# A four-batch transformer layer: weight halves and a function table earlier, the last router logits in one bank, half of the column one-hots on ScalarE, a unit matrix after the first gather

## What was changed

The first weight's split (Wk) stands ahead of the transposed x in the list of steps, instead of between its third and fourth quarter. ScalarE runs one Exp on a single column before it waits for the constants. In the last batch the transposes of x2 go to the `pair` banks, which rotate by three, instead of `misc`; the four tiles' logits go to one bank side by side, and VectorE copies them once, 256 columns, instead of four times 64. Of each part's four one-hot columns VectorE makes two; ScalarE makes the other two as relu(id - id * (j - col)^2), a square to PSUM and a relu from it. In the expert phase the unit matrix is made after the first expert's two gathers and not ahead of them.

```diff
@@ -236,7 +236,7 @@
     def put(pos, kind, n, i=0):
         at.append((pos + shift(kind, n, i), len(at), (kind, n, i)))
 
-    for i, pos in enumerate((-34.0, -33.0, -18.0, -8.5)):
+    for i, pos in enumerate((-180.0, -33.0, -18.0, -8.5)):
         put(pos, "w", i)
     for b in range(B):
         a0, a3 = slot_start(unit(b, 0, 0)), slot_start(unit(b, 0, NC_ - 1))
...
@@ -321,14 +321,16 @@
 KQ = {s: n for n, s in enumerate(s for s in STEPS if s[0] in "kq")}
 
 MISC = {s: n for n, s in enumerate(s for s in STEPS if s[0] in
-        ("turn", "denom", "k", "q", "xT", "v", "x2T", "lg", "places", "suffix", "slot") and (s[0] != "slot" or s[2] == 0))}
+        ("turn", "denom", "k", "q", "xT", "v", "x2T", "lg", "places", "suffix", "slot") and
+        (s[0] != "slot" or s[2] == 0) and (s[1] + 1 < B or not (s[0] == "x2T" or s[0] == "lg" and s[2])))}
 MISC_ORDER = list(MISC)
 
 TMP = {s: n for n, s in enumerate(s for s in STEPS if s[0] in ("xT", "k", "q", "x2T"))}
 TMP_ORDER = list(TMP)
 
 PAIR_USES = [use for s in STEPS for use in
-             ([s + (0,), s + (1,)] if s[0] in "ST" else [s + (0,)] if s[0] in ("projA", "back") else [])]
+             ([s + (0,), s + (1,)] if s[0] in "ST" else
+              [s + (0,)] if s[0] in ("projA", "back") or s[:2] == ("x2T", B - 1) else [])]
 PAIR = {use: n for n, use in enumerate(PAIR_USES)}
 PAIRS = 3
 
...
@@ -548,13 +557,16 @@
                 return place_read, n + 1
             if kind == "slot":
                 return slot_read, 1
-            return {"xT": xt_scaled, "v": v_ready, "x2T": x2t_copied, "lg": logit_copied, "suffix": suffix_copied}[kind], n * NC_ + i + 1
+            return {"xT": xt_scaled, "v": v_ready, "x2T": x2t_copied, "lg": logit_copied, "suffix": suffix_copied}[kind], (
+                n * NC_ + (1 if kind == "lg" and n == B - 1 else i + 1))
 
         def tmp_release(use):
 
             kind, n, i = use
             if kind == "xT":
                 return xt_lo, n * NC_ + i + 1
+            if kind == "x2T" and n == B - 1:
+                return logits_made, i + 1
             if kind == "x2T":
                 return misc_filled, MISC["lg", n, i] + 1
             return part_lo, KQ[kind, n, i] + 1
...
@@ -571,6 +583,8 @@
                 return s_read, n * 6 + i * 2 + h + 1
             if kind == "T":
                 return exped, n * 6 + i * 2 + h + 1
+            if kind == "x2T":
+                return x2t_copied, n * NC_ + i + 1
             if kind == "projA":
                 return proj_read, n * 2 + i + 1
             return back_read, seen(n)
...
@@ -714,6 +728,7 @@
             pool.memset(max_cols[:, :, :], 0.0)
             pool.memset(least[:, :, :], MASKED_BIAS / SCALE)
             pool.iota(ids_all[:, :], [[P, B * NT]], base=1, channel_multiplier=1, allow_small_or_imprecise_dtypes=True)
+            pool.iota(minus_ids[:, :], [[-P, NT]], base=-1 - (B - 1) * S, channel_multiplier=-1, allow_small_or_imprecise_dtypes=True)
             pool.iota(counting[:, :], [[1, P]], base=0, channel_multiplier=0, allow_small_or_imprecise_dtypes=True)
             pool.iota(col2e[:, :], [[2, E]], base=1, channel_multiplier=0,
                       allow_small_or_imprecise_dtypes=True)
...
@@ -977,18 +992,20 @@
                     last = nc.tensor.matmul(bank[:, :], tri[:, :], vals[n % 2][:, i, :], start=(i == NT - 1), stop=True)
                     last.then_inc(misc_filled, 1)
                 elif kind == "x2T":
-                    bank = take_misc(step)
+                    bank = take_misc(step) if n + 1 < B else take_pair("x2T", n, i)[:, 0, :]
                     pe.wait_ge(normed[2], n + 1)
-                    transposed(bank, [x1[n % 2][:, i, c * P:(c + 1) * P] for c in range(NC_)]).then_inc(misc_filled, 1)
+                    last = transposed(bank, [x1[n % 2][:, i, c * P:(c + 1) * P] for c in range(NC_)])
+                    last.then_inc(misc_filled if n + 1 < B else x2t_turned, 1)
                 elif kind == "lg":
-                    bank = take_misc(step)
+                    lo, ends = (0, True) if n + 1 < B else (i * E, i == NT - 1)
+                    bank = misc if n + 1 == B and i else take_misc(step)
                     if n == 0 and i == 0:
                         pe.wait_ge(consts_loaded, 16 * 3)
                     pe.wait_ge(x2t_copied, n * NT + i + 1)
                     turned = tmp[TMP["x2T", n, i] % 2]
                     for c in range(NC_):
-                        last = nc.tensor.matmul(bank[:, 0:E], turned[:, c * P:(c + 1) * P], wr_sb[:, c, :], start=(c == 0), stop=(c == NC_ - 1))
-                    last.then_inc(misc_filled, 1)
+                        last = nc.tensor.matmul(bank[:, lo:lo + E], turned[:, c * P:(c + 1) * P], wr_sb[:, c, :], start=(c == 0), stop=(c == NC_ - 1))
+                    last.then_inc(misc_filled if ends else logits_made, 1)
                 elif kind == "places":
                     bank = take_misc(step)
                     pe.wait_ge(chosen_ready, n + 1)
...
@@ -1003,6 +1020,7 @@
                 elif kind == "slot":
                     bank = misc if i else take_misc(step)
                     pe.wait_ge(matched, i + 1)
+                    pe.wait_ge(matched_too, i + 1)
                     rows, cols = one_hots(i)
                     for k in range(CHOICES):
                         last = nc.tensor.matmul(bank[:, 0:P], rows[:, k, :], cols[:, k, :], start=(i == 0 and k == 0),
...
@@ -1015,6 +1033,9 @@
 
         @block.scalar
         def _(act):
+            act.wait_ge(pool_ready, 1)
+            act.activation(first[:, :], zeros[:, 0:1], ACT.Exp)
+
             act.wait_ge(pool_ready, 3)
 
             def do(kind, n, i):
...
@@ -1095,9 +1116,27 @@
                         act.wait_ge(tail_ready, n * NC_)
                     act.activation(suffix[:, i, :], misc[:, :], ACT.Copy).then_inc(suffix_copied, 1)
                 elif kind == "x2T":
-                    wait_misc(act, step)
+                    if n + 1 < B:
+                        wait_misc(act, step)
+                    else:
+                        act.wait_ge(x2t_turned, i + 1)
                     wait_tmp(act, step)
-                    act.activation(tmp[TMP[step] % 2][:, :], misc[:, :], ACT.Copy).then_inc(x2t_copied, 1)
+                    act.activation(tmp[TMP[step] % 2][:, :], misc[:, :] if n + 1 < B else pair_of("x2T", n, i)[:, 0, :],
+                                   ACT.Copy).then_inc(x2t_copied, 1)
+                elif kind == "slot":
+                    if i == 0:
+                        act.wait_ge(cols_known, 1)
+                    rows, cols = one_hots(i)
+                    t, before = i * CHOICES // TOPK, i * CHOICES % TOPK
+                    away = [p2[:, 2 * (i % 2) + m, 0:P] for m in range(CHOICES // 2)]
+                    for m in range(CHOICES // 2):
+                        j = before + 2 * m + 1
+                        act.activation(away[m], counting[:, :], ACT.Square, bias=col8[:, t, j:j + 1], scale=-1.0).then_inc(squared, 1)
+                    for m in range(CHOICES // 2):
+                        act.wait_ge(squared, i * (CHOICES // 2) + m + 1)
+                        last = act.activation(cols[:, 2 * m + 1, :], away[m], ACT.Relu, bias=ids_all[:, n * NT + t:n * NT + t + 1],
+                                              scale=minus_ids[:, t:t + 1])
+                    last.then_inc(matched_too, 1)
                 elif kind == "logits":
                     act.wait_ge(logits_ready, n + 1)
                     if n:
...
@@ -1248,10 +1287,14 @@
                 elif kind == "norm2":
                     normalize(2, n + 1, x1[n % 2])
                 elif kind == "lg":
-                    wait_misc(dve, step)
+                    if n + 1 < B or i == NT - 1:
+                        wait_misc(dve, ("lg", n, i if n + 1 < B else 0))
                     if n and i == 0:
                         wait_misc(dve, ("places", n - 1, 0))
-                    dve.tensor_copy(logit[:, i, :], misc[:, 0:E]).then_inc(logit_copied, 1)
+                    if n + 1 < B:
+                        dve.tensor_copy(logit[:, i, :], misc[:, 0:E]).then_inc(logit_copied, 1)
+                    elif i == NT - 1:
+                        dve.tensor_copy(logit[:, :, :].rearrange("p t e -> p (t e)"), misc[:, 0:NT * E]).then_inc(logit_copied, 1)
                 elif kind == "logits":
                     dve.drain()
                     for t in range(NT):
...
@@ -1310,14 +1353,14 @@
                     dve.tensor_scalar(row8[:, :, :], row8[:, :, :], WHOLE, WHOLE, ALU.add, ALU.subtract)
                     dve.drain()
                     dve.scalar_tensor_tensor(out=col8[:, :, :], in0=row8[:, :, :], scalar=-float(P), in1=key8[:, :, :],
-                                             op0=ALU.mult, op1=ALU.add)
+                                             op0=ALU.mult, op1=ALU.add).then_inc(cols_known, 1)
                     dve.drain()
                 elif kind == "slot":
```

(21 more changed lines are left out.)

## The program it belongs to

```python
# x: (4, 512, 512) f32; 16 heads of 32; 64 experts, top 8, capacity 256
def block(x, ctx):
    x = layernorm(x + mhsa(layernorm(x) * g + b; Wq, bq, Wk, bk, Wv, bv, Wo, bo, causal))
    x = layernorm(x + mha(q=x, k=ctx, v=ctx, causal with bias -10000))
    logits = x.reshape(-1, 512) @ router_weight            # (2048, 64)
    topw, topi = top_k(softmax(logits), 8); topw /= sum(topw)
    # each expert takes its tokens in order of token, at most 256 of them
    xe[e, pos] = x[token]
    ye = (silu(xe @ gate_proj) * (xe @ up_proj)) @ down_proj   # 512 -> 192 -> 512
    x = layernorm(x + sum of topw * ye over the 8 experts of a token)
    return x
```

## Baseline

| what | value |
|---|---|
| median of 3 runs | 1373.68 us (1371.27 to 1373.79) |
| the profiled execution | 1368.33 us, span 1366.5 us |
| TensorE, VectorE, ScalarE, GpSimd busy | 86%, 71%, 55%, 56% of the span |
| TensorE from 40 to 60 us | busy 19.15 us of 20 |
| TensorE in the two slices from 752 to 820 us | 4 and 4 tenths busy, granted clock 5 and 6 tenths |
| last x2T transposes, each tile (line 837) | 1.12 us, the first starts at 764.04 us |
| last logits, each tile (line 990) | 1.97 us |
| VectorE's first and last part of the one-hots (lines 1318, 1322) | start at 790.00 and 801.43 us |
| last product of one-hots (line 1008) | starts at 803.19 us, 1.16 us |
| experts' unit matrix on GpSimd (lines 1451, 1453) | starts at 805.73 us, the first gather at 806.81 us |

### One profiled run, no edit

The page is one execution under the profiler, slowest core; times in us unless marked ns, Lnnn a source line. Parts: engine busy times, 40 slices in busy tenths (PEclk is TensorE's granted clock), DMA queues, the critical chain, the costliest instruction groups (busy, mean ns, idle before and its releaser), DMA issues. The chain is left out here.

```text
span 1366.5 us, 27307 instructions
## 1 busy us (share of the span) xinstructions
PE 1176.5 (86%) x10800; PEld 917.2 (67%) x10800; DVE 964.1 (71%) x1602; ACT 750.4 (55%) x1110; POOL 760.4 (56%) x767
## 2 busy tenths in 40 slices
PE   3988899899988989988887449999999999999940
PEld 2755566566655656746554349998999999999940
DVE  5566646887577884588864367888788787888825
ACT  3344444555335454354454117777778777787833
POOL 4023014263142773358567644787788887888735
PEclk9999899999999999999999569999999999999975
DMA  9514101031020301041410129999999999999777
GB/s 279 190 63 140 46 1 63 2 124 63 2 97 2 111 15 63 32 159 33 117 67 2 62 74 289 301 300 296 290 302 300 301 295 293 302 298 271 142 154 276
DMA packets 94605, 212.40 MB, mean 155 GB/s; under 512 B 16912, under 2 KB 28432, under 8 KB 92176
## 3 DMA queue, kind: packets, MB, share of 16 engines
q1 hardware_dynamic: 62736, 139.29, 30.4%
q0 software_dynamic: 31744, 71.37, 22.2%
HBM read 153.82 MB, written 56.80 MB: 154 GB/s over the span
## 5 line engine op out<-in xcount | busy, mean ns | idle before, releaser
L773 POOL TENSOR_SCALAR_AFFINE_SELECT p<-p 128x256 f32<-128x256 f32 x256 | 126.1, 512 | 319.4 <-ACT p L1068 316.5
L1469 POOL DMA_INDIRECT residual_sum<-y,slots x128 | 254.9, 1992 | 81.8 <-ACT y L1598 58.1
L1167 DVE TENSOR_REDUCE neg_max<-pair 128x2 f32<-128x1024 f32 (+3 forms) x256 | 195.4, 817 | 44.3 <-PE pair L903 43.1
L1510 PE MATMUL ps_gu<-exT_hi,gu_hi 128*128 128x256 f32 x768 | 223.0, 290 | 0.0
L1510 PE MATMUL ps_gu<-exT_hi,gu_lo 128*128 128x256 f32 x768 | 218.1, 284 | 0.0
L1510 PE MATMUL ps_gu<-exT_lo,gu_hi 128*128 128x256 f32 x768 | 217.9, 284 | 0.0
L1068 ACT ACTIVATE p<-pair 128x1024 f32<-128x1024 f32 (+1 forms) x192 | 158.7, 879 | 87.6 <-PE pair L925 86.1
L1461 POOL DMA_INDIRECT xe<-x_and_gates,slots x128 | 139.0, 1086 | 39.1 <-issue 21.2
L1510 PEld LDWEIGHTS ps_gu<-exT_hi,gu_hi 128*128 128x128 f32 x768 | 148.7, 194 | 0.0
L1510 PEld LDWEIGHTS ps_gu<-exT_lo,gu_hi 128*128 128x128 f32 x768 | 147.8, 192 | 0.0
L1510 PEld LDWEIGHTS ps_gu<-exT_hi,gu_lo 128*128 128x128 f32 x768 | 147.5, 192 | 0.0
(11 more groups left out here) (251 smaller groups left out, 2844.6 us busy)
## 6 DMA issues: line engine op xcount, KB each, us to landing
gu<-in_gate_up SPq DMA_DIRECT2D x16, 768.0 KB, 8.8
w_hi_vo<-wv_wo_halves SPq DMA_DIRECT2D x7, 1024.0 KB, 4.8
w_lo_vo<-wv_wo_halves SPq DMA_DIRECT2D x7, 1024.0 KB, 7.3
late_w_hi_k<-in_gate_up SPq DMA_DIRECT2D x8, 768.0 KB, 8.5
late_w_lo_k<-in_gate_up SPq DMA_DIRECT2D x8, 768.0 KB
late_w_hi_q<-in_gate_up SPq DMA_DIRECT2D x8, 768.0 KB, 8.6
late_w_lo_q<-in_gate_up SPq DMA_DIRECT2D x8, 768.0 KB, 8.7
late_w_hi_vo<-in_gate_up SPq DMA_DIRECT2D x8, 768.0 KB, 8.8
```

Source lines behind the costliest of these rows:

```text
L773: last = pool.affine_select(out=corner, in_=corner, compare_op=ALU.is_ge, fill=0.0, base=0, pattern=[[0, 2], [1, P]], channel_multiplier=-1)
L1167: last = dve.tensor_reduce(neg_max[n % 2][:, qi, heads(h)], pair_of("S", n, i, h)[:, :, at:at + width], AX.X, ALU.max, negate=True)
L1469: pool.indirect_dma_start(acc[e % 2], bass.IndirectOffsetOnAxis(ap=slots[:, e, t:t + 1], axis=0), y[e % 2][:, t, :], None, compute_op=ALU. ...
L1510: last = nc.tensor.matmul(dst, s, m, start=(n == 0), stop=(n == len(ops) - 1))
```

## Measured

The kernel now needs 0.74% less time.

In the first comparison the changed kernel took 1362.95 us (median of 4 runs, 1361.61 to 1364.58) against 1373.74 us for the kernel before: ratio 0.9926, 95% interval 0.9909 to 0.9943. In a second, longer one it took 1364.61 us (12 runs) against 1371.20 us (23 runs): ratio 0.9949, interval 0.9927 to 0.9971. It is faster by 0.5 to 0.7%, that is by 7 to 11 us; single runs of one kernel lie some 13 us apart, so that the sizes of the parts are read from marks in the traces. The profiled executions need care too: that of before took 1368.33 us, 5 us under its median, and that of the changed kernel 1364.58 us, so their spans, 1366.5 and 1362.7 us, differ by 3.8 us only.

The account below looks back on a forecast made before the run. From 40 us TensorE was taken as nearly always busy, at the phases' border a chain over four engines as setting the time; 3.5 + 4 + 2 + 2 = 11.5 us less gave 1362 us, range 1356 to 1368.5.

Parts of the forecast that it names:

- start: Kernel start: ScalarE's table load and Wk's high half go into waiting time, Wq's halves follow earlier; 3.5 us less.
- last logits: Last batch's transposes and logits, 16.0 us: free banks and one copy make TensorE's 12.4 us of work continuous; 4 us less.
- one-hots: Eight one-hot parts before the expert phase: ScalarE sets the pace at 1.35 us instead of 1.63; about 2 us less.
- both, at the opening: Last logits and one-hots together, before the expert phase: 6 us of gain, said to just fit the loaded table's limit.
- opening to first expert product: Expert phase: first gather goes out 0.7 us earlier, second may take 1 us instead of 2.40; 2 us less.
- The step after it: At the start, Wq's high half about 3.2 us earlier; VectorE starts Wq's low half at about 24 instead of 27.68 us.
- the loaded table: Before the expert phase: load issued at 794.36 us, 2 to 3 us to land, allows at most 7 to 8 us gain.
- Clock in the logits: Last logits: more than the 4 us gain if the clock rises.
- The forecast slower end: One-hots: square or relu in another table, 16 switches at 1.28 us add 20 us, about 1384 us; chance of slower 0.04.

## Review

### Why the prediction came out close, and the step of it that failed

Forecast were 1362 us as the sum of four terms: 3.5 us at the start, 4 at the last logits, 2 at the one-hots, 2 at the opening of the expert phase (its first instruction). Measured were 1362.95 us and a gain of 10.8 us in one comparison, and of 6.6 us in a longer one. The terms as the traces have them; "border" is the stretch from the last batch's first transpose to the opening:

| term | forecast | the part by itself | arrived |
|---|---|---|---|
| start | 3.5 us | 4.4 us (Wq's low half) | 4.6 us at the first attention output |
| last logits | 4 us | 5.3 us (16.27 to 10.95) | |
| one-hots | 2 us | 2.2 us (14.42 to 12.24) | |
| both, at the opening | 6 us | 7.5 us | 3.1 us (border 41.66 to 38.57) |
| opening to first expert product | 2 us | 1.4 us (13.46 to 12.02) | 1.4 us |

The last logits are counted from the first transpose to the end of the last copy, the one-hots from the columns' numbers being ready to the end of the last product. The sum of what arrived at these marks is 9.1 us, inside the intervals of both comparisons (7.8 to 12.5 and 4.0 to 10.0 us). That the first comparison stands within 1 us of the forecast is in part luck: the two terms at the border together brought half of what was counted, and the start 1.1 us more.

**The main cause of the gain is two independent stretches in which the chain had waits that other engines could fill: 4.6 us at the start and 3.1 us at the border.** With the start put back alone the first attention output came at 86.56 instead of 82.32 us, and the kernel was faster than the one before by only 0.1% (-1.2 to 4.1 us). With logits and one-hots put back the border took 41.67 instead of 38.57 us, and the kernel was faster by 0.2% (-0.4 to 6.2 us).

**Start: the mechanism right, its size too small.** That the table load (1.28 us) and Wk's high half (1.91 us) would fall into ScalarE's waiting time is what the trace shows, at 0.79 and 11.08 us. The step after it was off: Wq's high half came 2.5 us earlier (21.39 instead of 23.88 us) and not 3.2. But its low half on VectorE, which came behind Wk's low half and a piece of x before, now followed at once and started 4.36 us earlier, at 23.32 instead of 27.68 us, where about 3.7 was forecast.

**Logits and one-hots: each part right, their sum at the opening wrong.** Each part became shorter by a little more than forecast; ScalarE set the pace of the one-hots with 1.35 us a part, as estimated. The step that failed was that the loaded table is what else the border waits for, and that it allows 7 to 8 us of gain. The table did come last, by about 0.5 us (product done at 793.53, sum begun at 794.01 us when the load landed), but a harder bound stood behind it. The expert phase opened 8.16 us after the end of GpSimd's last scatter in all four traces in which that was later than the last slot: 791.03 to 799.19 in the changed kernel, 788.56 to 796.72 when it ran again, 792.06 to 800.22 with the start put back, 789.17 to 797.33 with VectorE making all one-hots. Where it was not, the opening came 0.27 to 0.28 us after the last slot. In the kernel before:

```profile
792.25 0.97 POOL L803 DMA_INDIRECT token_table<-ids_all,slot  x1 [0.30 <-issue]
...
805.13 0.29 DVE L1333 SCALAR_TENSOR_TENSOR slots<-slot_ids,pad_ids 128x128 int32<-128x128 f32 x1
805.70 0.10 POOL L1450 MEMSET fpower<- 128x4 f32 x1 [12.47 <-POOLq L368]
```

The scatters ended at 793.22, so the bound was 801.38 against an opening at 805.70: only 4.3 us were to be had, less 1.2 us by which the scatters now end later after the first transpose (30.4 instead of 29.2 us). That is the 3.1 us. The 1.2 us are in the scatters themselves: the last 24 of them took 25.3 us in sum instead of 24.1, as the one-hots are now made beside seven of them instead of three, and four of the seven take 1.06 to 1.54 us instead of 0.97. With eight scatters left out (their tokens missing) the gap vanished and the border took 34.14 us. The load of the table goes out 1.14 to 1.15 us after the last scatter in these four traces and moved with the scatters in that run, so the runs don't tell whether the 8.16 us belong to GpSimd's end or to this load; the row of the opening names GpSimd's own queue (8.16 <-POOLq).

So the parts do not add. With the logits put back alone the border took 0.9 us longer, with the one-hots put back alone no longer (38.60 us, median 1361.41 us beside 1364.61 for the changed kernel), with both 3.1 us longer.

**Clock in the logits.** The forecast allowed for more if the clock rose there. It did not: granted 0.50, the 1.2 GHz level, through all 11 us from 760.6 to 771.6, though TensorE was busy 10.4 of them. The 5.3 us come from closing gaps alone.

**Opening: 1.4 instead of 2 us.** The first gather now goes out 0.73 instead of 1.11 us after the opening, 0.4 us earlier where 0.7 was forecast: GpSimd now stands idle for 0.63 us ahead of it, against 0.43 in the kernel before. The second takes 0.96 instead of 2.40 us, because VectorE's split of the first expert's weights no longer runs beside it. Of these 1.8 us 0.35 went again, as TensorE's first transpose came 2.98 instead of 2.63 us after the end of that gather. The long gather did not disappear, it moved to a later one (2.50 us, issued at 804.47, 0.08 us after that split had begun at 804.39). The Trainium skill, "SBUF — State Buffer", section "Who interferes with whom", says that a VectorE instruction with two SBUF inputs contends with a GpSimd instruction that reads SBUF, over a port pair that one of them holds exclusively. The trace agrees for this gather, which reads its slots from SBUF: the split ends at 806.15, and the gather, 0.96 us alone, ends 0.82 us later, at 806.97. In the kernel before they ended at 809.69 and 810.51, 0.82 us apart too. This part was not put back by itself; its size is read from one trace without it (13.46 us from the opening to the first expert product) and seven with it, 11.97 to 12.04 us.

**The forecast slower end did not come.** Square and relu needed no load of a function table: the changed kernel has two, as before, and of these only the one for the experts' silu comes after the start. The Trainium skill, "ScalarE: Activation LUTs", section "Table sets: the hidden batching unit", says that relu and other cheap functions are in every set. The trace agrees for relu, and shows the same for square beside exp: 16 of each ran without a load.

**What stays open.** How much of the 9.1 us reaches the end. In three kernels the marks promise as much as the whole times allow, or more: 4.5 us with the start put back (measured -1.2 to 4.1), 6.0 with the border put back (-0.4 to 6.2), 13.5 with eight scatters left out (5.5 to 12.7). Something is lost in the expert phase, it seems: from the first expert product to the last took 489.1 us in the profile before and 489.3 to 494.5 us in the seven others, 492.3 in the mean. TensorE's transposes in that stretch waited 4.3 us in sum for gathered tokens in the kernel before and 6.0 to 7.7 us in the seven; one such wait, 31 to 32 us after the first product, took 1.8 to 3.8 us in them, and the only one near it before, at 37 us, 0.6 us. All seven have the unit matrix behind the first gathers, and that edit was never put back alone, so whether it costs later what it gains at the opening isn't shown. With one trace of the kernel before, chance isn't ruled out either. What fills the 8.16 us wasn't looked into either.

### What to carry to other kernels

When several pieces of one chain are shortened before a barrier, list for every engine when it could be at the barrier at the earliest, not only the engine that is last now: here 7.5 us of shorter work bought 3.1 us, since the bound behind GpSimd's last scatter stood only 4.3 us before the old opening. One of the two parts alone, the logits, would have brought all of it (border 38.60 us). After GpSimd's list of indirect DMAs the next block opened 8.16 us later at the earliest in this kernel, so the thing to shorten next is that list; with a quarter of the last 32 scatters left out the border took 34.14 us. Follow a gain to the end of the kernel as well: marks (start of a batch, length of the border) show a part of half a per cent where single executions lie 13 us apart, but only tens of runs say what is left of it.
